# Int8 weights transposed by DMA, last ternary weight built on VectorE

## What was changed

Both quantised weights are turned by one DMA transpose each, issued by SyncE as soon as the weight is quantised; the turned tensors have another layout, 16 blocks of 128x128, and the second product reads its moving operand as two runs of 128. TensorE's transposes, the PSUM copies and their semaphores are gone. VectorE makes both halves of wsyn in the third batch. It compares wfin with the lower threshold in the fourth batch, makes wfin's first half after the first product's input is quantised, and its second half after the hidden values are quantised. GpSimd's three operations for wfin are gone.

```diff
         w2s = sb("w2s", [P, KD, HID])
         w1q = sb("w1q", [P, FT, D], FP16)
         w2q = sb("w2q", [P, KD, HID], FP16)
-        w1qT = sb("w1qT", [P, KD, HID], FP16)
-        w2qT = sb("w2qT", [P, FT, D], FP16)
+        w1qT = sb("w1qT", [P, FT * KD, P], FP16)
+        w2qT = sb("w2qT", [P, KD * FT, P], FP16)
         wk = sb("wk", [P, KD, D])
         wo = sb("wo", [P, KD, D])
         wsyn = sb("wsyn", [P, KD, HID])
         wfin = sb("wfin", [P, FT, D])
         tsyn = sb("tsyn", [P, KD, HID], FP16)
         tfin = wfin
-        tfin_h = w1qT[:, :, :].rearrange("p k n -> p (k n)").rearrange("p (f d) -> p f d", f=FT)
+        tfin_h = w1qT[:, :, :].rearrange("p a n -> p (a n)").rearrange("p (f d) -> p f d", f=FT)
         bsyn3 = w2s[0:96, 0, 0:HID // 2].bitcast(BF16)
         bout3 = w2s[0:96, 0, HID // 2:HID // 2 + D // 2].bitcast(BF16)
 
...
             for dst, src, s in ((w1s, w1, ld_w1), (wout, w_out, ld_out), (w2s, w2, ld_w2), (wsyn, wsyn_t, ld_syn),
                                 (wfin, wout_t, ld_fin), (wk, wk_t, ld_wk), (wo, wo_t, ld_wo)):
                 sp.dma_start(dst[:, :, :], src.rearrange("(k p) n -> p k n", p=P)).then_inc(s, 16)
+            sp.wait_ge(w_quant, 1)
+            sp.dma_start_transpose(w1qT[:, :, :], w1q[:, :, :].rearrange("p f d -> p (f d)")).then_inc(w1_turned, 16)
+            sp.wait_ge(w_quant, 2)
+            sp.dma_start_transpose(w2qT[:, :, :], w2q[:, :, :].rearrange("p m n -> p (m n)")).then_inc(w2_turned, 16)
             for t in range(T):
                 if t < T - 1:
                     sp.wait_ge(fin_ready, t + 1)
...
             three_parts(bout3, bo, bsb[:, 0:D])
             pool.tensor_tensor(wq, row[0:B * BLK, ROWS["rms_w"][0]:ROWS["rms_w"][1]],
                                row[0:B * BLK, ROWS["query"][0]:ROWS["query"][1]], ALU.mult).then_inc(bias_ready, 1)
-
-            pool.wait_ge(tern_ready, 2)
-            pool.wait_ge(ld_fin, 16)
-            flat = wfin[:, :, :].rearrange("p f d -> p (f d)")
-            step(pool.tensor_scalar(minus, flat, nth[:, 1:2], 1.0, ALU.is_lt, ALU.mult))
-            step(pool.tensor_scalar(flat, flat, th[:, 1:2], 1.0, ALU.is_gt, ALU.mult))
-            pool.tensor_tensor(flat, flat, minus, ALU.subtract).then_inc(tfin_ready, 1)
 
             for t in range(0, T, 2):
                 pool.wait_ge(f2_scaled, t + 1)
...
             for u in range(4, B * PAIRS):
                 exponentiate(u)
 
-            act.wait_ge(wT_ready, B)
-            nc.scalar.activation(w2qT[:, :, P:2 * P], bank(6).bitcast(FP16).rearrange("p (f n) -> p f n", f=FT),
-                                 ACT.Copy).then_inc(wT_last, 1)
-
-
             act.wait_ge(act_step, 2)
             load_table(ACT.Gelu)
             act.wait_ge(sx_ready, 1)
...
             nc.scalar.activation(keys_j, keys, ACT.Square, accum_out=kss[:, :]).then_inc(keys_sq, 1)
             act.wait_ge(score_dif, 1)
             nc.scalar.activation(sexp[:, :, :], sdif[:, :, :], ACT.Exp).then_inc(score_exp, 1)
-            act.wait_ge(tfin_ready, 1)
+            act.wait_ge(tfin_ready, 2)
             nc.scalar.activation(tfin_h, tfin[:, :, :], ACT.Copy).then_inc(tfin_half, 1)
 
             def evac_x2T(b):
...
                 dve.tensor_scalar(minus, w[:, :, :].rearrange("p a n -> p (a n)"), nth[:, i:i + 1], None,
                                   ALU.is_lt).then_inc(tern_low, 1)
 
-            def ternary(w, q, i, part=slice(0, 2 * HID)):
+            def ternary(w, q, i, part, ready):
 
                 flat_w = w[:, :, :].rearrange("p a n -> p (a n)")[:, part]
                 flat_q = q[:, :, :].rearrange("p a n -> p (a n)")[:, part]
                 dve.wait_ge(tern_low, i + 1)
                 dve.scalar_tensor_tensor(out=flat_q, in0=flat_w, scalar=th[:, i:i + 1], in1=minus[:, part], op0=ALU.is_gt,
-                                         op1=ALU.subtract).then_inc(tern_ready, 1)
+                                         op1=ALU.subtract).then_inc(ready, 1)
 
             def out_weights():
 
...
                 dve.tensor_reduce(ymax[:, b:b + 1], bank(7), AX.X, ALU.max, apply_absolute_value=True)
                 dve.tensor_copy(yT[:, :, S * b:S * b + S],
                                 bank(7).rearrange("p (m n) -> p m n", m=KD)).then_inc(y_moved, 1)
-
-            def move_wT(i):
-                dve.wait_ge(wT_ready, i + 1)
-                src = bank(6).bitcast(FP16)
-                if i < KD:
-                    dve.tensor_copy(w1qT[:, i, :], src).then_inc(wT_moved, 1)
-                else:
-                    dve.tensor_copy(w2qT[:, :, 0:P], src.rearrange("p (f n) -> p f n", f=FT)).then_inc(wT_moved, 1)
 
             def scale_diagonals():
                 for m in range(KD):
...
                 move_oTn(b)
                 if b + 1 < B:
                     move_o(2 * b + 2)
+                if b == 2:
+                    ternary(wsyn, tsyn, 0, slice(0, HID), tern_ready)
                 if b == 3:
-                    ternary(wsyn, tsyn, 0, slice(0, HID))
+                    dve.wait_ge(tern_ready, 2)
+                    ternary_low(wfin, 1)
                 move_y(b)
-                if b + 1 < B:
-                    move_wT(b)
+                if b == 2:
+                    ternary(wsyn, tsyn, 0, slice(HID, 2 * HID), tern_ready)
                 if b == 0:
                     quantise(w2s, w2q, w2_scaled)
                 if b == 1:
...
             dve.tensor_scalar(sc1[:, :], s1[:, :], sx[:, 0:1], None, ALU.mult).then_inc(yq_ready, 1)
             dve.wait_ge(s2row_ready, 1)
             dve.tensor_copy(s2row[:, :], bank(5)[:, 0:D]).then_inc(s2row_moved, 1)
-            ternary(wsyn, tsyn, 0, slice(HID, 2 * HID))
+            ternary(wfin, tfin, 1, slice(0, HID), tfin_ready)
             for f in range(FT):
                 dve.wait_ge(gelu_done, f + 1)
                 ins = dve.tensor_reduce(gmax[:, f:f + 1], hid[:, f, :], AX.X, ALU.max, apply_absolute_value=True)
...
                                                ALU.add))
                     dve.tensor_scalar(hq[:, f, cols_], hid[:, f, cols_], -ROUND, None, ALU.add).then_inc(hq_dve, 1)
             step(dve.tensor_scalar(scale2[:, :], s2row[:, :], sx[:, 1:2], None, ALU.mult))
+            ternary(wfin, tfin, 1, slice(HID, 2 * HID), tfin_ready)
             dve.wait_ge(xb2_ready, T)
             for t in range(T):
                 dve.wait_ge(f2_ready, t // TPB + 1)
...
                 if b == 0:
                     pe.wait_ge(kT_moved, T)
                 else:
-                    pe.wait_ge(wT_moved, b)
                     pe.wait_ge(y_moved, b)
                 for i in range(TPB):
                     for g in range(4):
...
                         ins = nc.tensor.matmul(bank(7)[:, S * m:S * m + S], wout[:, k, P * m:P * m + P],
                                                oTn[:, S * k:S * k + S], start=(k == 0), stop=(k == KD - 1))
                 ins.then_inc(y_ready, 1)
-
-            def transpose_w(i):
-                pe.wait_ge(w_quant, i // KD + 1)
-                pe.wait_ge(oTn_moved, i + 1)
-                dst = bank(6).bitcast(FP16)
-                for f in range(FT):
-                    src = w1q[:, f, P * i:P * i + P] if i < KD else w2q[:, i - KD, P * f:P * f + P]
-                    ins = nc.tensor.transpose(dst[:, P * f:P * f + P], src, ident_h[:, :])
-                ins.then_inc(wT_ready, 1)
 
             pe.wait_ge(consts, 1)
             transpose_x(0)
...
                         if b == B - 1:
                             keep_warm(2, 0)
                         project_out(b)
-                        transpose_w(b)
 
 
             pe.wait_ge(diag_ready, 1)
...
             keep_warm(3, 0)
             spread_max(0)
             keep_warm(10, 0)
-            pe.wait_ge(wT_moved, B - 1)
-            pe.wait_ge(wT_last, 1)
+            pe.wait_ge(w1_turned, 16)
             pe.wait_ge(yq_ready, 3)
             for f in range(FT):
                 if f >= 2:
                     pe.wait_ge(gelu_done, f - 1)
                 for n in range(2):
                     for k in range(KD):
-                        ins = nc.tensor.matmul(pairs[f % 2][:, 512 * n:512 * n + 512], w1qT[:, k, P * f:P * f + P],
+                        ins = nc.tensor.matmul(pairs[f % 2][:, 512 * n:512 * n + 512], w1qT[:, f * KD + k, :],
                                                yq[:, k, 512 * n:512 * n + 512], start=(k == 0), stop=(k == KD - 1))
                 ins.then_inc(f1_ready, 1)
             pe.wait_ge(gelu_done, FT)
...
             spread_max(1)
             keep_warm(6, 1)
             pe.wait_ge(s2row_moved, 1)
+            pe.wait_ge(w2_turned, 16)
             of_dve = 0
 
             def ffn2(f, t):
 
-                return nc.tensor.matmul(bank(4 + t // TPB)[:, D * (t % TPB):D * (t % TPB) + D],
-                                        hq[:, f, P * t:P * t + P], w2qT[:, f, :],
```

(10 more changed lines are left out.)

## The program it belongs to

```python
# layer 0: x = x + ffn(attention(x, cond)); 16 heads, each 16 wide; then
def _dyn_quant_linear(x, w, b):
    qx, sx = _quant_per_tensor(x)       # round(x / scale), scale = max|x| / 127
    qw, sw = _quant_per_channel(w)      # one scale for each output row of w
    acc = qx.int32 @ qw.T.int32
    return acc * (sx * sw) + b
h = gelu(_dyn_quant_linear(hidden, w1, b1))     # w1 (1024, 256)
y = _dyn_quant_linear(h, w2, b2)                # w2 (256, 1024)

# layer 1: x = x + ffn1(cond1(x)); cond1 is attention over 8 block sums, then a layernorm
z = x @ ternary(W_syn).T + b_syn                # W_syn (1024, 256)
hidden = relu(z) where z is among the row's top 102, else 0
out = layernorm(x + hidden @ ternary(W_out).T + b_out)
# ternary(W) = clip(round(W / mean|W|), -1, 1) * mean|W|
```

## The kernel as it stood

| | before |
|---|---|
| time, median of 3 runs | 246.06 us (243.5 to 246.06) |
| the profiled execution's own time | 244.66 us |
| span of its profile | 242.9 us |
| granted TensorE clock, mean | 0.959 of full |
| busy: TensorE | 200.6 us, 83% |
| busy: VectorE | 176.8 us, 73% |
| busy: ScalarE | 138.8 us, 57% |
| busy: GpSimd | 130.4 us, 54% |

### One profiled run, no edit

How to read it: one execution, slowest core, us unless ns; L and a number is a source line. 1 busy time by engine, 2 the same in 40 slices (tenths; PEclk the granted TensorE clock), 3 DMA queues, 4 the chain that set the end, 5 groups by cost and what they waited for, 6 DMA issues and landing times.

```text
span 242.9 us, 3894 instructions
## 1 busy us (share of the span) xinstructions
PE 200.6 (83%) x1384; PEld 122.7 (51%) x1384; DVE 176.8 (73%) x384; ACT 138.8 (57%) x210; POOL 130.4 (54%) x193
## 2 busy tenths in 40 slices
PE   6999997978999989787149969669999999579970
PEld 2656665434545555322027926334447858368560
DVE  2378987799676747888997835976949589697553
ACT  4387778997686821495910030369908689570320
POOL 7109667473000799999950429356400486781644
PEclk9999999999999999999957999999999999959997
DMA  5999600000000000000000000000000001000011
GB/s 143 368 366 397 202 4 0 3 0 3 0 3 3 0 3 0 0 0 0 0 3 0 1 0 3 0 0 1 3 1 0 0 0 46 3 23 23 0 43 43
DMA packets 6675, 10.24 MB, mean 42 GB/s; under 512 B 640, under 2 KB 5504, under 8 KB 6528
## 3 DMA queue, kind: packets, MB, share of 16 engines
q1 hardware_dynamic: 6656, 9.99, 11.9%
HBM read 8.94 MB, written 1.05 MB: 41 GB/s over the span
## 4 chain that ended last, share of the span: by engine, by line
PE 59%; DVE 21%; ACT 8%; POOL 5%; issue 4%; DVEq 1%; POOLq 0%; ACTq 0%
PE banks L1541 9%; PE banks L1218 9%; PE banks L1297 5%; PE banks L1423 4%; PE banks L1249 4%; PE banks L1498 4%; PE banks L1520 3%; PE banks L1329 3%; PE banks L1281 3%; ACT stacks L708 2%; POOL wsyn L523 2%; DVE stacks L1020 2%; DVE early L1022 2%; DVE s L870 2%; PE banks L1253 2%
## 5 line engine op out<-in xcount | busy, mean ns | idle before, releaser
L1218 PE MATMUL banks<-ident_h 128*128 128x512 f16 x158 | 41.3, 399 | 3.5 <-DVE ident_h L804 2.2
L651 ACT ACTIVATE probs<-banks,nbound 128x1024 f32<-128x1024 f32 x32 | 34.2, 1115 | 8.2 <-PE banks L1281 7.9
L1218 PEld LDWEIGHTS banks<-ident_h 128*128 128x128 f16 x158 | 15.6, 105 | 19.9 <-issue 3.6
L1541 PE MATMUL banks<-wfin,probs 128*128 128x256 f32 x96 | 23.3, 398 | 0.0
L1541 PEld LDWEIGHTS banks<-wfin,probs 128*128 128x128 f32 x96 | 18.7, 201 | 2.5
L752 ACT ACTIVATE early<-vaug,t 128x1024 bf16<-128x1024 f32 x16 | 18.2, 1138 | 0.6 <-POOL t L548 0.4
L1297 PE MATMUL banks<-probs,vaug 128*32 128x256 f32 x256 | 17.1, 385 | 0.2 <-ACT probs L651 0.2
L1423 PE MATMUL banks<-w2qT,early 128*128 128x256 f16 x64 | 9.9, 335 | 8.8 <-DVE early L1022 8.8
L1249 PE MATMUL banks<-wqkv,xnT 128*128 128x512 f32 x32 | 15.5, 606 | 0.4 <-ACT xnT L617 0.4
L1281 PE MATMUL banks<-stacks 64*128 64x256 f16 x128 | 12.4, 274 | 3.5 <-DVE early L862 2.0
L774 ACT ACTIVATE late<-banks,ne,rs 128x256 f32<-128x256 f32 x7 | 3.9, 562 | 19.7 <-POOL ne L566 19.7
(11 more groups left out here) (220 smaller groups left out, 534.9 us busy)
## 6 DMA issues: line engine op xcount, KB each, us to landing
row<-in_rows SPq DMA_DIRECT2D x1, 1536.0 KB, 11.3
xs<-in_x SPq DMA_DIRECT2D x4, 256.0 KB, 7.8
w1s<-in_w SPq DMA_DIRECT2D x1, 1024.0 KB, 13.3
w2s<-in_w SPq DMA_DIRECT2D x1, 1024.0 KB, 9.9
wsyn<-in_wsyn_t SPq DMA_DIRECT2D x1, 1024.0 KB, 11.5
wfin<-in_wout_t SPq DMA_DIRECT2D x1, 1024.0 KB, 13.8
out_x<-late SPq DMA_DIRECT2D x8, 128.0 KB, 1.7
wqkv<-in_w_qkv SPq DMA_DIRECT2D x1, 768.0 KB, 7.4
```

The costliest lines, as they stand in the source:

```text
L651: nc.scalar.activation(probs[:, u % 4, :], pairs[u % 2][:, :], ACT.Exp, bias=nbound[:, 0:1], scale=DH ** -0.5 / QK_SCALE ** 2).then_inc(ex ...
L1218: nc.tensor.matmul(bank(bk), ident_h[:, :], ident_h[:, :].unsqueeze(1).broadcast_to([P, 4, P]), start=True, stop=True)
L1541: ins = nc.tensor.matmul(product_bank(t), hT[:, t % 2, P * f:P * f + P], tfin[:, f, :], start=False, stop=(f == FT - 1), skip_group_check= ...
```

## Measured

Run time went down by 3.1%.

| | before | after |
|---|---|---|
| time, median (range) | 244.78 us (243.05 to 246.06) | 237.11 us (236.2 to 237.44) |
| ratio, 95% interval | | 0.9685 (0.9602 to 0.9768) |
| profiled execution, its span | 244.66, 242.9 us | 237.44, 235.6 us |
| GpSimd busy | 130.4 us | 113.3 us |
| VectorE busy | 176.8 us | 172.4 us |

The kernel is about 3.1% faster. The ratios in this document leave out slow executions, those over 1.5% above the fastest of their kernel, and so need not be the quotient of the medians beside them.

The account below looks back on a forecast made before the run. TensorE was taken to bound the kernel up to 97 us, and at 115 us VectorE's quantising, held up by GpSimd. Savings of 8.7 + 1.4 = 10.1 us from about 245 us gave 235.0 us, range 231.5 to 239.5.

Parts of the forecast that it names:

- In the attention, about 1.4 us: Attention: four groups of weight transposes, 0.45 us each, leave TensorE's chain, the last counting little; about 1.4 us saved.
- TensorE's half clock, which ran beside it, gives almost nothing more: Quantising of hidden values: VectorE's remaining 6.6 us stays, so TensorE's half clock beside it, until about 131 us, yields almost nothing.
- 8.7 for the held operations: Start of quantising the hidden values: first half-tile takes 0.9 us in place of 9.6 without GpSimd's operations; 8.7 us saved.
- The DMA transposes are free if they are quick enough: Weight turning: quantised weights are there at 60.2 and 66.8 us, wanted near 101 and 115 us; transpose price unknown.
- the tail of the forecast: DMA transposes: crossbar several times slower, say 50 us each on one queue; second lands near 160 us, kernel about 285 us.
- No cost: Comparison for the last weight, 1.72 us, beside TensorE's 2.0 us projection, replacing a half-tile of wsyn: costs nothing.

Follow-up runs that it names:

- the ternary part of the change alone: Kernel before with only wfin made by VectorE and GpSimd's three operations gone, weights still turned by TensorE and PSUM copies: 240.18 us beside 244.36, ratio 0.9736.

## Looking back

### Why the prediction was right, and where it was off

The forecast was 235.0 us with a range of 231.5 to 239.5, and faster with a chance of 0.90; the kernel took 237.11 us instead of 244.78. Direction and main cause were right, and the gain was 7.7 us where 10.1 were forecast.

**The main cause of the outcome** is that three long GpSimd operations no longer run beside VectorE's quantising of the hidden values. Before, the two VectorE operations that open this stage took 5.00 and 4.61 us, and ended 0.3 us after the GpSimd operations beside them; after, they took 0.49 and 0.43 us. The first scaling of the second product came 8.9 us earlier. The prediction said 8.7 us, from 9.6 us for the two less 0.9. With the ternary part of the change alone this stage took 9.1 instead of 17.9 us, and the kernel 240.18 instead of 244.36 us (ratio 0.9736); with the DMA transposes alone the ratio was 1.0029 (0.9987 to 1.007), and the hold of 4.99 and 4.60 us was there. And with the same GpSimd work cut into pieces of 256 columns, VectorE's two operations took 0.48 and 0.58 us: they were held by the length of one GpSimd operation.

The Trainium skill, "SBUF — State Buffer", section "Who interferes with whom", says that VectorE and GpSimd share a pair of SBUF ports, that a tensor_scalar can enter one of the modes of VectorE that need the pair, and that then whoever issues first has it for the whole instruction while the other "**fully blocks**". The trace before agrees in the long operations: the GpSimd one had begun 2.45 us before VectorE's of 5.00 us. The kernel with GpSimd's work in pieces agrees only in part, as told below. That the ports are the cause is the page's word; the runs show the hold and how it ends, and not what is shared.

Not every VectorE operation is held. The eight maxima in front of this stage, 128x1024 tensor_reduces, took 1.21 us each before, where the first of GpSimd's three operations ran beside most of them, and 1.21 us each after, without it.

**"In the attention, about 1.4 us"** is the term that was mis-sized. Taking the weight transposes off TensorE was to end the attention that much earlier, and it did: VectorE began to quantise y 1.5 us earlier. But the sum took that as kept to the end, and asked nothing of what the earlier VectorE work would meet there. It met GpSimd's bias work: three operations that took 0.91, 0.77 and 0.88 us before took 1.86, 1.42 and 0.88, the first product started at 101.65 instead of 101.79 us, and 0.1 us was left. When GpSimd's bias work was made to wait there, the first two took 0.75 and 0.69 us, and the first product started at 99.98 us; three of four executions took 234.08 to 236.02 us, where the changed kernel took 237.34 to 237.81 on the same chip, and the fourth took 239.28. It is the same cost that the prediction had found 15 us later, on a smaller scale. At each VectorE operation of this kind I should have asked what GpSimd is doing, also where today's trace shows little.

**"TensorE's half clock, which ran beside it, gives almost nothing more"** was right of the second product and left out what comes after. Before, TensorE idled 8.8 us, its granted clock fell to half between 120 and 121 us and stayed so until 131, beside a VectorE that set the pace, so it cost nearly nothing; from 131 to 155 us the clock was full. In the changed kernel it was full from 120 to 131 us, TensorE being busy for 91% of that time, and half in 131 to 135 and 138 to 142 us. In the first of these stretches TensorE is on the chain of waits: the key projection took 1.86 instead of 0.99 us, and with the warming matmuls near it (their results are not used; they only keep TensorE busy) most of the 1.2 us that were lost between the first scaling and the attention weights of layer 1 is there. The second stretch cost nothing that the chain shows up to 160 us. In a second execution of the same kernel TensorE had the full clock at both places, and the half clock lay at 155 to 159 us. There the chain from the last batch's transposes to the end of the synapse products took 6.7 us (154.33 to 161.00) instead of 5.0 before (163.32 to 168.31). So the half clock's place changes between executions, and about 1.2 to 1.7 us of it now falls on the path that before had fallen on idle time. What brings it on is not shown: with eight more matmuls in the gaps it came at 139 to 143 us, and the time moved by less than the scatter.

Together: of the 10.1 us forecast, 8.7 for the held operations came as 8.8 (8.9 less the 0.1 us of head start), 1.4 for the attention came as 0.1, and 1.6 us was lost behind the first scaling, for which the sum had no term. That is 7.3 us, the difference of the two spans. Of the 1.6 us, 0.4 was lost only behind the synapse products, up to whose end 7.7 us still stood (160.59 against 168.31 us); what took it is not known.

**"The DMA transposes are free if they are quick enough"** was right: 4.3 and 6.0 us to landing, where the tail of the forecast had 50 us each. (By its own terms that tail ends near 280 us, 235 and the 45 us from 115 to 160, and not 285.) **"No cost"** for the comparison of wfin behind TensorE's projection was nearly right: it took 2.23 us, not 1.72, and y was ready 0.1 us before it ended.

### What to carry to other kernels

A VectorE operation many times longer than the same form a few us later was held. Put the other engine's timeline beside it: if both end together, look at who shares something with it, here GpSimd. Cutting the other engine's work in pieces freed VectorE here, but the delay went to the sums that queue behind the pieces and to TensorE, which waits for them and came back at half clock (249.84 us in its one run, beside 244.36); moving the work to places where VectorE had room removed it. And a stage that is made to end earlier meets other neighbours, so a saving is counted only once it is followed to the next point where engines meet. Ten executions of the kernel with the DMA transposes alone differed by 3 us (243.4 to 246.5), the longer ones at the lower mean granted clock (0.957 and 0.939), so read the clock beside each time before you compare kernels that lie 1 or 2 us apart.

### What the runs showed of the hardware

- A DMA transpose of a 128x2048 float16 tensor inside SBUF landed 4.3 and 6.0 us after its issue, with no load beside it; SyncE took 1.40 and 1.91 us to issue them (the second up to 2.93 us in other executions). That is 122 and 87 GB/s, by 0.52 MB over those times. The Trainium skill, "Advanced Engine Details and Errata", section "X-Bar Transpose (TRN2)", expects 350 to 400 GB/s; these two small ones, timed with their fixed part, stay far below.
- The hold between GpSimd and VectorE is not one of whole instructions when the GpSimd operations are short. With pieces of 256 columns, which took 1.14 us each beside VectorE's maxima, five pieces got through from 114.6 to 124.0 us while VectorE did 7.5 us of operations in 8.5 us. Put end to end these would be 13 us. The pieces took up to 2.10 us, VectorE's 0.43 us operation 0.58. Why a long operation holds VectorE to its end and a short one hardly does is open.
- A scalar_tensor_tensor of 1,024 columns, 1.28 us alone, took 2.97 us when a GpSimd operation of 2.13 us had begun 0.24 us before it (in the kernel whose bias work waits for VectorE).
- Eight tensor_reduces of 128x1024 on VectorE took 1.21 us each with and without a GpSimd tensor_scalar of 7.18 us beside them, and GpSimd's operation was no longer than the one that VectorE waited for (7.17 us).
- TensorE's granted clock fell to half while TensorE idled for 8.8 us, and in the kernel with GpSimd's work in pieces for 8.3 us, and stayed so for 10 and 17 us. It also fell after 11 us in which TensorE was busy for 91%.
